# First stage and causal attention in one block, with part of the first chunk's maxima among the stacking

## The diff under test

The first stage and the causal stage become one block. Units 0 to 7 of the first chunk are issued ahead of the last two selection groups, units 8 to 11 among them, in three fixed banks (0 to 2); VectorE takes their maxima at the matching places, and takes the last middle part ahead of stacking group 6 instead of behind it. `Plan` starts with these 12 units done. In the first windowed layer the inverse deviations of blocks 2 and 3 move from GpSimd's rounds 0 and 2 to 3 and 7, the table scalings from rounds 4, 5, 8, 9 to 5, 6, 9, 10, the layer norm of block 1 on ScalarE from ahead of round 0 to its end, those of blocks 2 and 3 from rounds 3 and 5 to 5 and 9, the turning of x from place 1 to place 2 of four rounds, and closing step 11 from ahead of round 0 to between the two projections of round 0.

```diff
+EARLY_UNITS, FIRST_UNITS, EARLY_BANKS = 12, 8, 3
 # Plan.lay
+        for n in range(EARLY_UNITS):
+            b = n % EARLY_BANKS
+            self.unit_bank.append(b)
+            self.unit_prior.append(free[b][1])
+            max_end.append(-4.0)
+            free[b] = (-4.0, (UNIT, n + 1))
 # first_attention; one nc.Block() in place of two
+    def early_units(j):
+        n = j // 2 - PAIRS * (NB - 1)
+        rest = EARLY_UNITS - FIRST_UNITS
+        return range(FIRST_UNITS + rest * n // PAIRS, FIRST_UNITS + rest * (n + 1) // PAIRS) if n >= 0 else ()
 # vector: in stack(n), behind each pair j
+                    for unit in early_units(j - 1) if j % 2 else ():
+                        take_early(unit)
 # vector: for n in range(2 * NB + LAG)
+                if n == 2 * NB:
+                    for unit in range(FIRST_UNITS):
+                        take_early(unit)
+                    take_middle(n - 1)
                 if 0 <= n - LAG < 2 * NB:
                     stack(n - LAG)
-                if 0 <= n - 1 < 2 * NB:
+                if 0 <= n - 1 < 2 * NB - 1:
                     take_middle(n - 1)
-            for n in range(len(units)):
+            for n in range(EARLY_UNITS, len(units)):
                 take_max(n)
 # tensor: in select(n), behind each pair j
+                    for unit in early_units(j):
+                        max_scores(unit)
 # tensor: for n in range(2 * NB + LAG)
+                if n == 2 * NB:
+                    pe.wait_ge(s_const, 16 * 5)
+                    pe.wait_ge(s_byact, PAIRS)
+                    pe.wait_ge(s_bydve, PAIRS)
+                    pe.wait_ge(s_prod, 4 * NB)
+                    for unit in range(FIRST_UNITS):
+                        max_scores(unit)
                 if 0 <= n - LAG < 2 * NB:
                     select(n - LAG)
+            pe.wait_ge(s_byact, NB * PAIRS)
+            pe.wait_ge(s_bydve, NB * PAIRS)
+            pe.wait_ge(s_vc, NB)
+            pe.wait_ge(s_vset, 2)
 # close_gpsimd
         def step(t):
-            if t in (0, 2):
-                inverse_deviation(t // 2 + 2)
-            if t in (4, 5, 8, 9):
-                scale(t // 4 + 1, t % 2)
+            if t in (3, 7):
+                inverse_deviation(t // 4 + 2)
+            if t in (5, 6, 9, 10):
+                scale(t // 4 + 1, (t - 1) % 2)
 # layer_programs
     def turns_x(i):
-        return i // TPB + 1 if i % TPB == (2 if prior else 1) and i // TPB + 1 < NB else 0
+        return i // TPB + 1 if i % TPB == 2 and i // TPB + 1 < NB else 0
 # turn_x
             if b >= 1:
-                pe.wait_ge(s_vc, TPB * (b - 1) + (1 if prior else 0))
+                pe.wait_ge(s_vc, TPB * (b - 1) + 1)
 # tensor
             close_step(10)
-            close_step(11)
             pe.wait_ge(close["first"], 16)
             pe.wait_ge(close["zeroed"], 4)
         for i in range(ROUNDS):
             if i < T:
                 project(i, 0)
+            if close and i == 0:
+                close_step(11)
 # scalar
             copy_turned(9)
-            copy_turned(10)
-            layer_norm(1)
             act.wait_ge(close["picked"], 4)
         for i in range(ROUNDS):
             if i < T:
                 square(i, 0)
+            if close and i == 0:
+                copy_turned(10)
...
-            if close and i in (3, 5):
-                layer_norm(i // 2 + 1)
+            if close and i in (0, 5, 9):
+                layer_norm(i // TPB + 1)
```

More of the change, by code:

```diff
@@ L301, in stacked, with width, own, own_with_max @@
         return (s_byact if mine else s_bydve), sum(by_scalar(u) == mine for u in PICKED[:j + 1])
+    OB = 7
+    scale = float(DH) ** -0.5
+    s_sm = [sem(f"max_scores{par}") for par in range(2)]
+    s_smr = sem("max_taken")
+    s_mneg, s_two = sem("row_max"), sem("max_split_steps")
+    s_turn = sem("max_turned")
+    s_mrow = [sem(f"max_rows_in{i}") for i in range(2)]
+    s_st = [sem(f"scores{par}") for par in range(2)]
+    s_e, s_av, s_oc = sem("exps"), sem("values"), sem("out_copied")
+    plan = Plan()
+    units, steps = plan.units, plan.steps
+    def width(n):
+        k, t, pair, c, par = units[n]
+        return min(BLK, P * (t + 1) - BLK * c)
+    def own(par):
+        return slice(HALF * par, HALF * par + SPLIT)
+    def own_with_max(par):
+        return slice(HALF * par, HALF * par + SPLIT + 2)
+    def early_units(j):
+        n = j // 2 - PAIRS * (NB - 1)
+        rest = EARLY_UNITS - FIRST_UNITS
+        return range(FIRST_UNITS + rest * n // PAIRS, FIRST_UNITS + rest * (n + 1) // PAIRS) if n >= 0 else ()
     with nc.Block() as block:
@@ L322, in _ @@
                 sp.dma_start(dst[:, :, :], a[name]).then_inc(s_const, 16)
+            for k, (q, g) in enumerate(CHUNKS):
+                sp.wait_ge(s_e, plan.turn_slot[k] + 1)
+                for w in range(2):
+                    for par in range(2):
+                        at = HALF * par + SPLIT + w
+                        sp.dma_start(qs[at:at + 1, 2 * g:2 * g + 2, q, :],
+                                     mrow[4 * w + 2 * par:4 * w + 2 * par + 2, k % 2, :]).then_inc(s_mrow[k % 2], 16)
+            for k in (NC - 2, NC - 1):
+                sp.wait_ge(s_mrow[k % 2], 64 * (k // 2 + 1))
         @block.gpsimd
@@ L357, in _, with take_max, row_max, take_early @@
                 take_high(n)
+            for k in range(NC):
+                pool.wait_ge(s_mneg, TPB * (k + 1))
+                if k >= 1:
+                    pool.wait_ge(s_two, 3 * k)
+                pool.tensor_copy(mhigh[:, :, :], mneg[:, k, :, :]).then_inc(s_two, 1)
+                pool.wait_ge(s_two, 3 * k + 1)
+                if k >= 2:
+                    pool.wait_ge(s_turn, k - 1)
+                pool.tensor_copy(mtwo[:, k % 2, :, 0:4], mhigh[:, :, :]).then_inc(s_two, 1)
+                pool.wait_ge(s_two, 3 * k + 2)
+                pool.tensor_tensor(mtwo[:, k % 2, :, 4:8], mneg[:, k, :, :], mtwo[:, k % 2, :, 0:4],
+                                   ALU.subtract).then_inc(s_two, 1)
         @block.vector
         def _(dve):
+            def take_max(n):
+                k, t, pair, c, par = units[n]
+                row = TPB * k + t % TPB
+                if row >= 2 and (pair % 2, c, par) == (0, 0, 0):
+                    dve.wait_ge(s_mneg, row - 1)
+                dve.wait_ge(s_sm[par], n // 2 + 1)
+                dve.tensor_reduce(mpart[:, t % 2, 2 * par + pair % 2, c:c + 1], ps[:, plan.unit_bank[n], 0:width(n)],
+                                  X_AXIS, ALU.max).then_inc(s_smr, 1)
+            def row_max(n):
+                k, t, pair, c, par = units[n]
+                dve.wait_ge(s_smr, n + 1)
+                dve.tensor_reduce(mneg[:, k, t % TPB, :], mpart[:, t % 2, :, 0:t // TPB + 1], X_AXIS,
+                                  ALU.max, negate=True).then_inc(s_mneg, 1)
+            def take_early(n):
+                take_max(n)
+                if units[n + 1][1] != units[n][1]:
+                    row_max(n)
             def stats(g):
@@ L411, in _, with copy_max, exps, copy_out @@
                     products(n)
+                if n == 2 * NB:
+                    for unit in range(FIRST_UNITS):
+                        take_early(unit)
+                    take_middle(n - 1)
                 if 0 <= n - LAG < 2 * NB:
                     stack(n - LAG)
-                if 0 <= n - 1 < 2 * NB:
+                if 0 <= n - 1 < 2 * NB - 1:
                     take_middle(n - 1)
+            for n in range(EARLY_UNITS, len(units)):
+                take_max(n)
+                if n > EARLY_UNITS and units[n - 1][1] != units[n][1]:
+                    row_max(n - 1)
+            row_max(len(units) - 1)
         @block.scalar
         def _(act):
+            def copy_max(k):
+                act.wait_ge(s_turn, k + 1)
+                if k >= 2:
+                    act.wait_ge(s_mrow[k % 2], 64 * (k // 2))
+                act.activation(mrow[:, k % 2, :], ps[0:8, plan.slot_bank[plan.turn_slot[k]], :], ACT.Copy).then_inc(s_e, 1)
+            def exps(s, j):
+                k, kt = steps[s]
+                q, g = CHUNKS[k]
+                off = max(0, kt - TPB * q) * P
+                par = plan.par[s][j]
+                act.wait_ge(s_st[par], plan.scores_done[s][j])
+                if s >= DEPTH and j == 0:
+                    act.wait_ge(s_av, s - DEPTH + 1)
+                act.activation(probs[:, s % DEPTH, j // 2, par, 0:BLK - off], ps[:, plan.slot_bank[plan.score_slot[s][j]], 0:BLK - off],
+                               ACT.Exp, scale=scale).then_inc(s_e, 1)
+            def copy_out(k):
+                q, g = CHUNKS[k]
+                act.wait_ge(s_av, plan.steps_through[k])
+                act.activation(outT[:, g, q * BLK:(q + 1) * BLK], ps[:, OB, :], ACT.Copy).then_inc(s_oc, 1)
             def copy_turned(b):
@@ L468, in _ @@
                     middle(n)
[L470 to L528, removed]
@@ L531, in first_attention @@
```

(94 more changed lines are left out.)

## The computation

```python
x = L0_attn_x                                # (1, 2048, 128), float32
x = x + _L0_attn_ref(_layernorm(x), ...)     # 16 heads of 8: rope on q and k, causal softmax, @ Wo.T
x = x + _L0_ffn_ref(_layernorm(x), ...)      # two layers, each:
#   q, k, v = split(shift_token(x) @ wqkv); q, k = l2norm * scale, then rotary_xpos
#   x = x + local_attention(q, k, v) @ wo    # 8 heads of 64, windows of 64, each sees the one before
#   h = layernorm(shift_token(x)) @ w1 + b1; a, g = split(h)
#   x = x + (a * gelu(g)) @ w2 + b2
```

## The kernel as it stood

| what | us |
|---|---|
| median of 3 executions (863.57 to 866.55) | 865.06 |
| the profiled execution: its own time | 865.0 |
| the profiled execution: its span | 863.2 |
| TensorE matmul busy | 791.0 (92%) |
| VectorE busy | 656.3 (76%) |
| ScalarE busy | 588.5 (68%) |
| GpSimd busy | 328.1 (38%) |

### One profiled run, no edit

One profiled execution on the slowest core, in us unless ns is written; L12 is line 12 of the kernel. 1 busy time (PEld: TensorE's weight loads), 2 busy tenths in 40 slices (PEclk: granted clock), 3 DMA queues, 4 the chain that ended last, 5 costly groups with the idle time before them and its releaser, 6 DMA issues. The chain is left out here.

```text
span 863.2 us, 20149 instructions
## 1 busy us (share of the span) xinstructions
PE 791.0 (92%) x7712; PEld 426.0 (49%) x7712; DVE 656.3 (76%) x1313; ACT 588.5 (68%) x1324; POOL 328.1 (38%) x288
## 2 busy tenths in 40 slices
PE   4767999999999999999999779999999889999998
PEld 2324434443343333233326546666775557666755
DVE  5768889999999999999703676877754677777653
ACT  4662467778786888888895467677763467776742
POOL 4420000000000000000001799999753898899440
PEclk9985979999999999999999999999999999999999
DMA  6000000000000000000004311121230011211101
GB/s 198 1 1 2 2 2 3 2 2 2 2 2 1 1 3 2 1 3 2 2 1 164 106 39 32 33 47 34 47 116 4 13 39 36 45 36 32 43 22 38
DMA packets 26547, 24.96 MB, mean 29 GB/s; under 512 B 12458, under 2 KB 19924, under 8 KB 26196
## 3 DMA queue, kind: packets, MB, share of 16 engines
q1 hardware_dynamic: 26452, 23.67, 10.1%
HBM read 12.13 MB, written 1.05 MB: 15 GB/s over the span
## 5 line engine op out<-in xcount | busy, mean ns | idle before, releaser
L704 DVE TENSOR_REDUCE max_part<-ps 128x1 f32<-128x512 f32 (+3 forms) x640 | 341.9, 602 | 15.9 <-PE ps L581 8.1
L660 ACT ACTIVATE probs<-ps 128x512 f32<-128x512 f32 (+3 forms) x640 | 290.0, 559 | 69.0 <-PE ps L597 34.9
L581 PE MATMUL ps<-k_stack,q_stack 48*128 48x512 bf16 (+3 forms) x640 | 161.2, 364 | 4.3 <-DVE max_part L704 1.9
L597 PE MATMUL ps<-q_stack,k_stack 50*128 50x512 bf16 (+3 forms) x640 | 156.9, 358 | 5.4 <-DMA q_stack<-max_rows 4.7
L612 PE MATMUL ps<-probs,v_rows 128*32 128x512 f32 (+3 forms) x1280 | 153.1, 551 | 2.4 <-ACT early L666 1.2
L687 POOL CAST max_high<-max_neg 128x16 bf16<-128x16 f32 x16 | 3.1, 196 | 356.7 <-DVE max_neg L711 356.7
L1533 POOL TENSOR_TENSOR norms<-norms,minus_half 128x16 f32<-128x16 f32 x32 | 93.7, 2929 | 2.7
L581 PEld LDWEIGHTS ps<-k_stack,q_stack 48*128 48x128 bf16 x640 | 49.2, 96 | 87.0 <-DVE max_part L704 44.8
L597 PEld LDWEIGHTS ps<-q_stack,k_stack 50*128 50x128 bf16 x640 | 45.5, 94 | 85.9 <-ACT probs L660 46.7
L1617 DVE TENSOR_TENSOR early<-ps,xpos_tab 128x512 f32<-128x512 f32 x64 | 41.5, 686 | 54.3 <-PE ps L1164 49.1
L1525 POOL TENSOR_TENSOR early<-early 128x1024 f32<-128x1024 f32 x32 | 75.6, 2362 | 13.6 <-DVE early L1604 13.6
(11 more groups left out here) (126 smaller groups left out, 1299.8 us busy)
## 6 DMA issues: line engine op xcount, KB each, us to landing
v_shifted<-v_l SPq DMA_DIRECT2D x62, 130.0 KB, 2.4
early<-in_rope SPq DMA_DIRECT2D x4, 512.0 KB, 7.8
xpos_tab<-in_xpos SPq DMA_DIRECT2D x2, 1024.0 KB, 6.5
wqkv<-in_wqkv SPq DMA_DIRECT2D x2, 768.0 KB, 7.4
xpos_tab<-in_xpos SPq DMA_DIRECT2D x2, 768.0 KB, 9.5
x_rows<-in_x SPq DMA_DIRECT2D x4, 256.0 KB, 4.7
q_stack<-max_rows SPq DMA_DIRECT2D x64, 2.0 KB
early<-xa SPq DMA_DIRECT2D x32, 32.0 KB
```

What stands on the lines that cost most here:

```text
L581: mm = pe.matmul(dst, qs[own(par), pair, t // TPB, t % TPB * P:(t % TPB + 1) * P], ks[own(par), pair, c, 0:keys], start=True, stop=not diag)
L597: mm = pe.matmul(dst, ks[own_with_max(par), pair, kt // TPB, kt % TPB * P:(kt % TPB + 1) * P], qs[own_with_max(par), pair, q, off:BLK], st ...
L660: act.activation(probs[:, s % DEPTH, j // 2, par, 0:BLK - off], ps[:, plan.slot_bank[plan.score_slot[s][j]], 0:BLK - off], ACT.Exp, scale= ...
L704: dve.tensor_reduce(mpart[:, t % 2, 2 * par + pair % 2, c:c + 1], ps[:, plan.unit_bank[n], 0:width(n)], X_AXIS, ALU.max).then_inc(s_smr, 1)
```

## Timing with the edit

The kernel now needs 0.84% less time.

| | us |
|---|---|
| before, median of 7 executions (862.63 to 866.98) | 865.21 |
| changed, median of 7 executions (855.98 to 861.24) | 856.46 |
| ratio, 95% interval | 0.9916 (0.9894 to 0.9939) |
| profiled execution of the changed kernel: time, span | 856.32, 854.5 |

What follows compares the result with a forecast made beforehand. VectorE was taken to bound the causal stage and GpSimd, without a break from 483.56 us, the first windowed layer. Gains of 2.2 us and 0.5 us sum to 2.7 us, giving 862.3 us, range 857.5 to 867.0 us.

Steps and rivals of the forecast that it cites:

- The causal part: From selection's end into the causal stage: GpSimd gets the first chunk's maxima near 74.3 instead of 76.54 us, 2.2 us.
- the delay: End of the stacking: the early units put it 2.5 us later, near 71.2 us.
- The last middle part's new place: Between the last two stacking groups: taking it ahead of them, where it had held TensorE up, gives back about 1 us.
- The border between the blocks: Between first stage and causal stage: the wait of 0.83 us shrinks by about a third.
- The start of the layer: Head of the first windowed layer: layer norm leaves the path, closing step 11 delays the second projection; gain of 0.5 us.
- The deviations and scalings only change places on it, so only its start counts.: First windowed layer: GpSimd works without a break from 483.56 us, so moving its work gains nothing beyond an earlier start.

Runs made afterwards that it cites:

- causal part alone: First stage and causal stage (`first_attention`, `Plan`) as changed, windowed layers as in the kernel before; 861.35 us beside 864.28 us, ratio 0.9971.
- layer part alone: Windowed layers (`layers`, `layer_programs`) as changed, everything ahead of them as in the kernel before; 860.67 us beside 864.28 us, ratio 0.9958.
- only the later moves made: Kernel before with deviations, scalings, layer norms of blocks 2 and 3 and turning of x moved later; 862.54 us beside 864.28 us, ratio 0.9978.

## Review

### Why the direction was right and the size was not

The prediction said 862.3 us, 2.7 us less than before, with a range of 857.5 to 867.0 us. The median is 856.46 us, below the range; before times the ratio, 865.06 x 0.9916 = 857.8 us, is just inside. Faster was right. The gain was 7.3 us by the ratio, more than twice the forecast. That the range just held it is luck: no term of the sum stood for the 3.1 us that were won between the layers' rotations.

**The main cause.** The change fills idle time in two places. In the last selection groups VectorE had worked 12.74 of 20 us and now takes twelve of the first chunk's maxima there; the first chunk's row maxima are ready 2.68 us earlier, counted from stacking group 5, and the causal part alone measured 861.35 us beside 864.28 us. In the first windowed layer some of GpSimd's work (the inverse deviation of a block) was moved out of the rounds that GpSimd bounds; with the two moved deviations alone put back in their old rounds, the stretch of the layers' rotations was 2.45 us longer. With the start 0.5 us earlier the layer part is worth 3.6 us in all, and the layer part alone measured 860.67 us beside 864.28 us. Three stretches of the trace repeat within 0.2 us in all runs with the same code in them: from VectorE's first copy of stacking group 5 to GpSimd's first split of row maxima (2.68 us shorter with the change), from ScalarE's last copy of the causal output to GpSimd's first rotation, its sum of the two halves of q and k in a round of a windowed layer (0.51 us shorter), and from the first to the last of these rotations (3.12 us shorter). They give 2.68 + 0.51 + 3.12 = 6.31 us, which is a ratio of 0.9927 and lies in the interval.

**The causal part: right in mechanism, a little small.** Forecast was that VectorE's early maxima delay the end of the stacking by 2.5 us but shorten what follows by 4.7 us, 2.2 us in all. Counted from stacking group 5, VectorE's last copy of the stacks ends 16.17 us after it instead of 14.85 us (69.41 - 53.24 and 68.72 - 53.87), so the delay is 1.3 us, about half of the forecast: the maxima fell into more idle time than was thought. From that copy to the first split it is 3.8 us instead of 7.8 us, 4.0 us shorter; that is 0.7 us less than forecast, as much as the maximum of the last of the twelve units and the row maximum after it, 0.55 and 0.16 us, which stand behind the last copy. In all 2.68 us. The last middle part's new place was put at 1 us; with it put back alone the stretch grew by 0.72 us. The border between the blocks was put at a third of 0.83 us; with the blocks merged and no early maxima the stretch shrank by 0.12 us, and the time did not change (ratio 0.9995, 0.9979 to 1.0012).

**The start of the layer: right.** Forecast was 0.5 us, from ScalarE's layer norm leaving the path ahead of the first squares while closing step 11 delays the second projection. The first rotation comes 0.51 us sooner after the causal stage, GpSimd's wait ahead of it falls from 2.29 to 1.79 us, and with only the later moves made it stayed at 2.29 us. What the two parts are worth singly was not tried.

**The step that failed: "The deviations and scalings only change places on it, so only its start counts."** It took GpSimd, busy without a break from 483.56 us on, for the bound of all sixteen rounds, and its sum of work for the length of the layer. The work is indeed the same (328.1 and 328.0 us busy). But the bound changes inside the layer. These are two stretches of the kernel before, early and in the middle of the layer (window, length, busy us and instructions of TensorE, its weight loads, VectorE, ScalarE and GpSimd, granted clock as a share of full speed, DMA share, GB/s):

```profile
500.00:510.00 10.00, 7.83 (x60) 3.77 (x60) 7.28 (x16) 6.86 (x19) 9.61 (x7) 1.00 0.25 55
...
540.00:560.00 20.00, 19.54 (x235) 13.42 (x228) 16.53 (x29) 13.58 (x34) 17.92 (x10) 1.00 0.16 35
```

In the early rounds GpSimd is busy throughout, and the next rotation follows 7.6 to 7.7 us after the last, 8.8 us where a table scaling stands between, or 9.64 to 9.75 us where a deviation does. Later TensorE is the engine that is busy throughout, VectorE waits for it in each round, and GpSimd waits for VectorE's sums of squares. A round is then longer: for rotations 8 and 9 of the kernel before, counted from 0, VectorE's products begin 8.63 us apart.

```profile
548.06 1.29 DVE L1617 TENSOR_TENSOR early<-ps,xpos_tab 128x512 f32<-128x512 f32 x2 [1.29 <-PE ps L1164]
...
556.69 1.29 DVE L1617 TENSOR_TENSOR early<-ps,xpos_tab 128x512 f32<-128x512 f32 x2 [1.27 <-PE ps L1164]
```

A deviation that stands in round 0 or 2 is paid in full, and one in round 7 fills such waits. The same products in the changed kernel's timeline:

```profile
538.63 1.29 DVE L1643 TENSOR_TENSOR early<-ps,xpos_tab 128x512 f32<-128x512 f32 x2 [1.29 <-PE ps L1189]
...
547.26 1.29 DVE L1643 TENSOR_TENSOR early<-ps,xpos_tab 128x512 f32<-128x512 f32 x2 [1.26 <-PE ps L1189]
```

The round is 8.63 us long here too, with a deviation on GpSimd beside it. From rotation 7 to rotation 10 the changed kernel needs 28.24 us with that deviation, and 27.99 us with the deviations put back in rounds 0 and 2: it costs 0.25 us in all. From rotation 0 to 7 the kernel with both deviations early needs 60.16 us, the changed one, with one of them in round 3, 57.87 us: 2.29 us. So the second deviation makes nearly all of the gain, as far as the spacings tell; no kernel moved one of the two alone. The first, from round 0 to 3, costs as much in its new place (rotations 3 and 4 are 9.63 us apart) as in the old (9.75 us). Put back together, they took 2.45 of the 3.12 us. GpSimd's waits in rounds 7 to 13 of the kernel before, 0.45, 1.03, 0.35 and 0.84 us, can be read in its trace; of the layer's course the forecast used one row, the first rotation. Whether the remaining 0.67 us come from the scalings, the layer norms or the turning of x was not tried.

These lengths are differences of starting times, not durations. The Trainium skill, Perfetto Trace Analysis, section GPSIMD Engine Instruction, advises to time GpSimd "by the start-to-start spacing of consecutive instructions", since its reported spans don't compose. Here a round's four rows add up to 2.35 + 0.25 + 2.93 + 1.90 = 7.43 us where the spacing of rotations is 7.6 us; the difference is small, but as large as some terms of this sum.

**What the single pair of traces overstated.** The spans lie 8.7 us apart, 2.4 us more than the three stretches that repeat. 0.63 us come ahead of stacking group 5, a stretch that took 52.29 to 54.33 us in the eight profiles. 1.6 us come between the splits of chunks 0 and 3. There TensorE's granted clock falls from 1.00 to 0.50 (from 2.4 to 1.2 GHz) for some microseconds, and VectorE starves if that meets a place where TensorE is busy throughout. These are stretches of 4 us, with the columns as above, of the kernel before:

```profile
104.00:108.00 4.00, 2.85 (x27) 1.67 (x27) 3.76 (x11) 0.59 (x1) 0.34 (x2) 1.00 0.00 1
108.00:112.00 4.00, 2.83 (x25) 1.14 (x25) 4.00 (x11) 2.33 (x5) 0.00 (x0) 0.84 0.00 1
112.00:116.00 4.00, 4.00 (x22) 1.34 (x21) 2.58 (x6) 1.80 (x4) 0.00 (x0) 0.50 0.00 0
116.00:120.00 4.00, 4.00 (x19) 0.98 (x17) 2.62 (x6) 2.06 (x4) 0.00 (x0) 0.50 0.00 0
120.00:124.00 4.00, 3.98 (x47) 1.90 (x44) 3.20 (x9) 3.12 (x6) 0.21 (x2) 0.88 0.02 4
```

and of the kernel with the layer part alone, whose causal stage is the same code:

```profile
104.00:108.00 4.00, 2.38 (x17) 1.07 (x16) 4.00 (x11) 0.00 (x0) 0.00 (x0) 0.65 0.01 2
108.00:112.00 4.00, 4.00 (x27) 1.24 (x24) 3.77 (x9) 3.02 (x7) 0.00 (x0) 0.50 0.00 0
112.00:116.00 4.00, 4.00 (x24) 1.24 (x23) 2.01 (x5) 1.79 (x5) 0.00 (x0) 0.57 0.00 0
116.00:120.00 4.00, 4.00 (x36) 1.52 (x35) 3.87 (x9) 3.56 (x8) 0.00 (x0) 1.00 0.00 0
120.00:124.00 4.00, 4.00 (x63) 2.78 (x60) 3.95 (x15) 3.35 (x7) 0.61 (x3) 1.00 0.03 6
```

The clock falls some 5 us sooner here (4 us sooner counted from the first split, which this run had 1.4 us earlier), while TensorE has only 2.38 us of work in 4 us, and is back by 116 us; VectorE is busy 17.6 of these 20 us, against 16.2 us before. The same code thus took 45.68 us instead of 47.03 us. The other profiles bear this out: read in stretches of 2 us, this fall of the clock came about 34 us after the first split in the three kernels that took 47.0 to 47.1 us, and about 30 us after it in the five that took 45.3 to 45.7 us. The four kernels with early maxima were all on the short side, three of the four without them on the long one, so the change may make the good meeting likelier; with one profile of each that is not shown. The causal part alone measured 2.5 us and the layer part alone 3.6 us, about the 2.7 and 3.6 us of their repeating stretches, so the times show nothing of it; but their intervals (1.0 to 4.0 us and 2.2 to 5.1 us) leave room for 1 us.

### What to carry to other kernels

An engine that is busy without a break at the head of a pipelined loop need not bound its whole length: cut the loop by rounds, compare the spacing of one mark in each, and look where that engine begins to wait and which one is busy throughout in its place. Work that must be done somewhere belongs in the rounds that another engine bounds. Idle time of the engine that bounds the next stage is worth filling ahead of that stage, even if the stage before ends later by it; here copies of the stacks that end 1.3 us later still made the next stage's first result 2.7 us earlier.

### What was not expected of the hardware

The granted clock parts the executions of the changed kernel. The seven were 855.98 to 857.36 us at a mean clock of 0.973 or 0.974 (five), and 860.94 and 861.24 us at 0.968 (two). A half of a hundredth of mean clock goes with about 4.5 us, more than either half of this change is worth. This does not hold for every kernel here: with the deviations put back, the fastest of four executions, 860.40 us, had the lowest clock, 0.968, and with the layer part alone the slowest of ten, 862.39 us, had 0.972, above the 0.968 and 0.970 of three faster ones. The Trainium skill, TensorE: Matmul & The Clock Gate, section What's actually happening, says that the monitor behind the clock is free-running and does not start afresh with a kernel; the traces agree in so far as the same causal code fell to the lower clock about 34 us after its first split in one run and 30 us after it in another.

Between 50 and 70 us the changed kernel had the lower clock (0.67 instead of 0.74), and it stayed at 0.50 from 70 to 78 us too, where the kernel before had 0.60 in the first half and 0.83 in the second. TensorE was busier there as well (17.22 instead of 12.85 us of the 20, with the early units in it), and still the stretch from stacking group 5 to the first split was 2.68 us shorter.
